# The first scan's input projection as one 32-column matrix, four batches side by side in the TensorE array

## The edit

The 32 columns of one batch's weights (12 rows of `dts`, 8 of `B` and `C`, 12 of zeros) are picked out of the old matrix once, by three VectorE operations. A chunk's projection is issued in one go when its fourth batch is ready: four matmuls, each into its own 32 columns of the array and 32 rows of the PSUM tile, with no accumulation between them. The tile has 128 rows, and its split works on all 128. The rows are ordered by batch, so each batch's 12 rows and 8 rows are stored by DMAs of their own, eight a chunk where there were two, and the scan's loads of `dt0` take 4 groups of 3 rows where they took 12 rows in a row.

```diff
--- before.py
+++ after.py
@@ -249,6 +249,12 @@
         for i in range(2):
             self.nc.vector.tensor_tensor(self.G[f"conv{i}"][:], bcast(self.in_w[i][:], 3), self.dw[i][:],
                                          ALU.mult).then_inc(self.conv_made, 1)
+        whole, each = self.G["l0_xproj"][:, 0, :], self.G["xproj"]
+        self.nc.vector.tensor_copy(each[:, 0:K4 * R0].rearrange("d (k r) -> d k r", r=R0),
+                                   whole[:, 0:B * K4 * R0].rearrange("d (k b r) -> d k b r", b=B, r=R0)[:, :, 0]).then_inc(self.conv_made, 1)
+        self.nc.vector.tensor_copy(each[:, K4 * R0:K4 * R0 + 2 * K4],
+                                   whole[:, 64:DI].rearrange("d (q b) -> d q b", b=B)[:, :, 0]).then_inc(self.conv_made, 1)
+        self.nc.vector.memset(each[:, K4 * R0 + 2 * K4:32], 0.0).then_inc(self.conv_made, 1)
 
     def dve_make(self, dve):
         nc, G, made, cast = self.nc, self.G, self.made, self.cast
@@ -563,14 +569,14 @@
         x, xn, sq, rs = ([m.sb(f"n_{n}{s}", [P, 2, CS]) for s in range(SLOTS)] for n in ("x", "xn", "sq", "rs"))
         cv = [m.sb(f"a_cv{s}", [P, B, (ROWS + 2) * W]) for s in range(2)]
         z = [m.sb(f"a_z{s}", [DI, B, CH]) for s in range(2)]
-        bc = [m.sb(f"a_bc{s}", [DI, 3, CH], BF16) for s in range(2)]
-        rest = [m.sb(f"a_rest{s}", [DI, CH]) for s in range(2)]
+        bc = [m.sb(f"a_bc{s}", [P, 3, CH], BF16) for s in range(2)]
+        rest = [m.sb(f"a_rest{s}", [P, CH]) for s in range(2)]
         qn = [m.ps(f"n_q{s}", [P, 4, CS]) for s in range(SLOTS)]
 
-        def bank(s, half):
-            return qn[s][0:DI, 2 * half:2 * half + 2, :].rearrange("d a t -> d (a t)")
-
-        q = [bank(3, r) for r in range(2)]
+        def bank(s, half, rows=DI):
+            return qn[s][0:rows, 2 * half:2 * half + 2, :].rearrange("d a t -> d (a t)")
+
+        q = [bank(3, r, P) for r in range(2)]
         norm = Norm(nc, m, G, "n", EPS6, qn, sq, rs)
         zeroed, ready, act_z, proj, hi, left, mid, lo = (
             m.sem(f"a_{n}") for n in ("zeroed", "ready", "act_z", "proj", "hi", "left", "mid", "lo"))
@@ -579,7 +585,7 @@
         conv = Conv(nc, m, "a", G["conv0"], G["c0_in"], G["c0_low"], cv, [bank(1, r) for r in range(2)],
                     [bank(2, r) for r in range(2)])
         weights = Weights(nc, m, D, G, qn[0][:, 0, 0:1], qn[0][0:DI, 0, P:P + DI], qn[0][:, 1:4, :])
-        nst = 16 * (J + 2)
+        nst = 16 * (J + 2 * B)
         block = scope.enter_context(nc.Block())
 
         def slot(n):
@@ -641,8 +647,10 @@
                 if i < 0:
                     return
                 sp.wait_ge(lo, done(i))
-                for name, rows in (("dt0", slice(0, B * K4 * R0)), ("bc0", slice(64, DI))):
-                    sp.dma_start(D[name][:, :, tokens(i)].rearrange("a r t -> r a t"), bc[i % 2][rows]).then_inc(stored[i % 2], 16)
+                for b in range(B):
+                    first, second, third = 32 * b, 32 * b + K4 * R0, 32 * b + K4 * R0 + 2 * K4
+                    sp.dma_start(D["dt0"][:, b, :, tokens(i)].rearrange("a r t -> r a t"), bc[i % 2][first:second]).then_inc(stored[i % 2], 16)
+                    sp.dma_start(D["bc0"][:, :, tokens(i)].rearrange("a (q b) t -> b q a t", b=B)[b], bc[i % 2][second:third]).then_inc(stored[i % 2], 16)
 
             for n in range(SLOTS):
                 load(n)
@@ -687,20 +695,18 @@
                 i, b = u // B, u % B
                 if u == 0:
                     pe.wait_ge(ready, SLOTS)
-                    pe.wait_ge(weights.conv_made, 2)
+                    pe.wait_ge(weights.conv_made, 5)
                 if b == 0:
                     pe.wait_ge(loaded[i % 2], 32 * (i // 2 + 1))
                 conv.products(pe, i % 2, b, u)
 
-            def project(u):
-                i, b = u // B, u % B
+            def project(i):
                 s = i % 2
-                if b == 0:
-                    pe.wait_ge(left, freed(i))
-                pe.wait_ge(act_z, done(u))
-                last = nc.tensor.matmul(q[s], G["l0_xproj"][:, b, :], z[s][:, b, :], start=(b == 0), stop=(b == B - 1))
-                if b == B - 1:
-                    last.then_inc(proj, 1)
+                pe.wait_ge(left, freed(i))
+                pe.wait_ge(act_z, done(B * i + B - 1))
+                for b in range(B):
+                    last = nc.tensor.matmul(q[s][32 * b:32 * b + 32, :], G["xproj"][:], z[s][:, b, :], start=True, stop=True)
+                last.then_inc(proj, 1)
 
             for n in range(AHEAD + 1):
                 if n < AHEAD:
@@ -710,8 +716,8 @@
             for u in range(UNITS + 2):
                 if u < UNITS:
                     convolve(u)
-                if u >= 2:
-                    project(u - 2)
+                if u >= 2 and (u - 2) % B == B - 1:
+                    project((u - 2) // B)
                 if norm_at(u) is not None:
                     centre(norm_at(u))
                 if norm_at(u - 1) is not None:
@@ -884,7 +890,7 @@
         def _(sp):
             def load_dt(k):
                 for g, part in enumerate(X_PARTS):
-                    sp.dma_start(dtx[k][DTR * g:DTR * g + DTR, :], D["dt0"][part, DTR * k:DTR * k + DTR, :]).then_inc(dt_loaded[k], 16)
+                    sp.dma_start(dtx[k][DTR * g:DTR * g + DTR, :], D["dt0"][part, :, R0 * k:R0 * k + R0, :]).then_inc(dt_loaded[k], 16)
                 sp.dma_start(dtx[k][BIAS_ROW:BIAS_ROW + 3, :], D["ones"].broadcast_to([3, T])).then_inc(dt_loaded[k], 16)
 
             def load_z(j):
@@ -1880,14 +1886,14 @@
 
 
 KEPT = [("conv0", [CIN, 3, DI], F32), ("conv1", [CIN, 3, DI], F32), 
-        ("low1", [CIN, DI], F32), ("left1", [C + 1, DI], F32), ("wdt", [DI + 1, P], F32), ("gate64", [64 + C, DI], F32), ("dmat", [DI, DI], F32),
+        ("low1", [CIN, DI], F32), ("left1", [C + 1, DI], F32), ("wdt", [DI + 1, P], F32), ("xproj", [DI, 32], F32), ("gate64", [64 + C, DI], F32), ("dmat", [DI, DI], F32),
         ("seld", [P, 32], F32), ("selc", [P, NS, 32], F32), ("minus1", [P, 1], F32),
         ("ln1", [P, 1], F32), ("out0", [P, J, 2, P], F32), ("out0_bias", [P, 1], F32), ("a1", [P, J, 4], F32)]
 KEPT += [(f"{n}_{i}", s, t) for i in range(2) for n, s, t in
          (("w1", [P, 4, DI], F8), ("w2", [DI, 4, P], F8), ("b1", [DI, 2], F32), ("b2", [P, 1], F32))]
 
 
-SCRATCH = [("xpad", [B, C + 1, H + 2, W], F32), ("z0", [J, P, T], F32), ("dt0", [3, B * K4 * R0, T], BF16),
+SCRATCH = [("xpad", [B, C + 1, H + 2, W], F32), ("z0", [J, P, T], F32), ("dt0", [3, B, K4 * R0, T], BF16),
            ("bc0", [3, 32, T], BF16), ("dtw0", [3, B * R0 + 1, J * K4 * P], BF16), ("y0", [J, P, T], F32), ("x2", [B, C, T], F32),
             ("gate1", [B, DI, T], F32), ("brow", [UNITS, NS, CH], F32), ("dldu", [UNITS, 2, DI, CH], F32),
             ("y1", [B, DI, T], F32)]
```

## What the kernel has to compute

```python
z = jnp.einsum('bchw,dc->bdhw', x, in_w) + in_b[None, :, None, None]
z = jax.lax.conv_general_dilated(z, dw_w, (1, 1), 'SAME', feature_group_count=D_INNER, ...)
z = z + dw_b[None, :, None, None]
z = z * jax.nn.sigmoid(z)
...
xs = jnp.stack([x0, x1, jnp.flip(x0, -1), jnp.flip(x1, -1)], axis=1)
x_dbl = jnp.einsum('bkdl,ked->bkel', xs, x_proj_weight)
dts_r = x_dbl[:, :, :DT_RANK]                      # DT_RANK = 3
Bs = x_dbl[:, :, DT_RANK:DT_RANK + D_STATE]        # D_STATE = 1
Cs = x_dbl[:, :, DT_RANK + D_STATE:]
dts = jnp.einsum('bkrl,kdr->bkdl', dts_r, dt_projs_weight)
```

## Where the time went without the edit

| what | value |
|---|---|
| median of three runs | 1581.51 us (1580.91 to 1585.74) |
| the profiled execution's own time | 1586.61 us |
| its span | 1584.7 us |
| TensorE busy in the span | 1235.0 us (78%) |
| VectorE busy | 1220.5 us (77%) |
| ScalarE busy | 1110.7 us (70%) |
| GpSimd busy | 905.2 us (57%) |

### Its profile

How to read it: one execution, slowest core, us unless ns; L and a number is a source line. 1 busy time by engine, 2 the same in 40 slices (tenths; PEclk the granted TensorE clock), 3 DMA queues, 4 the chain that set the end, 5 groups by cost and what they waited for, 6 DMA issues and landing times. The chain is left out here.

```text
span 1584.7 us, 14386 instructions
## 1 busy us (share of the span) xinstructions
PE 1235.0 (78%) x3822; PEld 436.1 (28%) x3822; DVE 1220.5 (77%) x1226; ACT 1110.7 (70%) x1643; POOL 905.2 (57%) x451
## 2 busy tenths in 40 slices
PE   3899935656554777777898998989989898776995
PEld 2344301111102555422222222222222221112663
DVE  1655638989882777505999999999999999993775
ACT  2677366767642777668888888988889888631664
POOL 2400049999993333227788777887778877750000
PEclk8999955555556999876988789887898978555997
DMA  5444390201002333229777877778777887615572
GB/s 147 118 141 121 98 184 24 106 0 48 6 40 73 95 99 88 75 75 213 183 167 173 191 178 170 171 173 190 174 177 168 177 186 164 147 37 129 121 177 58
DMA packets 136428, 200.53 MB, mean 127 GB/s; under 512 B 26739, under 2 KB 68770, under 8 KB 135564
## 3 DMA queue, kind: packets, MB, share of 16 engines
q1 hardware_dynamic: 133740, 196.15, 51.1%
q10 hardware_dynamic: 2160, 2.61, 0.6%
q0 software_dynamic: 448, 0.85, 0.2%
HBM read 145.93 MB, written 53.63 MB: 126 GB/s over the span
## 5 line engine op out<-in xcount | busy, mean ns | idle before, releaser
L1349 POOL TENSOR_TENSOR m_ub<-m_dlb,m_bt 128x1536 f32<-128x1536 f32 x128 | 440.4, 3442 | 145.7 <-DVE m_h L1703 139.7
L1703 DVE TENSOR_TENSOR_SCAN m_h<-m_qa,m_state,m_ub 128x512 f32<-128x512 f32 x384 | 463.7, 1261 | 53.3 <-POOL m_ub L1349 51.7
L1665 ACT ACTIVATE m_qa<-m_dlb,k_a 128x512 f32<-128x512 f32 x384 | 255.2, 685 | 109.5 <-DVE m_h L1703 104.0
L1714 DVE TENSOR_TENSOR m_g<-m_h,m_qc 128x1536 f32<-128x1536 f32 x128 | 221.7, 1732 | 18.4 <-issue 12.5
L1532 PE MATMUL m_qc<-m_bcr,k_selc 32*128 32x512 f32 x256 | 167.8, 739 | 83.0 <-DVE m_g L1714 82.7
L1074 POOL TENSOR_TENSOR b_u<-b_dl,b_z 128x1024 f32<-128x1024 f32 x48 | 124.4, 2594 | 155.9 <-DMA b_z<-scratch_z 151.5
L1549 PE MATMUL m_qy<-m_g,k_seld 128*32 128x512 f32 x768 | 168.4, 739 | 0.0
L939 PE MATMUL b_qb<-b_bc,k_pack_sel 96*128 96x512 bf16 x96 | 58.9, 613 | 100.7 <-DVE b_u L1021 92.4
L1085 POOL TENSOR_TENSOR b_y<-b_y,b_g 128x1024 f32<-128x1024 f32 x48 | 129.7, 2703 | 3.9 <-DVE b_g L1043 3.9
L1473 PE MATMUL m_qf<-m_cva,k_conv 113*96 113x504 f32 (+1 forms) x192 | 126.0, 808 | 5.0 <-PEq L1105 5.0
L1532 PEld LDWEIGHTS m_qc<-m_bcr,k_selc 32*128 32x128 f32 x256 | 42.9, 209 | 208.4 <-issue 190.0
(11 more groups left out here) (178 smaller groups left out, 2286.5 us busy)
## 6 DMA issues: line engine op xcount, KB each, us to landing
m_dlb<-scratch_dldu SPq DMA_DIRECT2D x128, 384.0 KB, 9.7
m_bt<-scratch_brow SPq DMA_DIRECT2D x128, 256.0 KB, 5.9
scratch_dldu<-m_dldu SPq DMA_DIRECT2D x32, 384.0 KB, 4.9
scratch_z<-a_z SPq DMA_DIRECT2D x24, 256.0 KB, 6.0
b_z<-scratch_z SPq DMA_DIRECT2D x3, 2048.0 KB, 11.8
scratch_y<-b_y SPq DMA_DIRECT2D x12, 512.0 KB, 2.6
c_y<-scratch_y SPq DMA_DIRECT2D x16, 384.0 KB, 3.4
scratch_gate<-m_gt SPq DMA_DIRECT2D x32, 192.0 KB, 4.8
```

Source lines behind the costliest of these rows:

```text
L1349: nc.gpsimd.tensor_tensor(ub[k % 3][:], dlb[u % 2][:, J:2 * J, :], bcast(bt[u % 2][:, n, :], J), ALU.mult).then_inc(ub_ready, 1)
L1665: nc.scalar.activation(q_a[:, j, :], dlb[u % 2][:, j, :], ACT.Exp, scale=G["a1"][:, j, n:n + 1]).then_inc(da, 1)
L1703: nc.vector.tensor_tensor_scan(h[k % 3][:, j, :], q_a[:, j, :], ub[k % 3][:, j, :], state[:, k % NS, j:j + 1], ALU.mult, ALU.add).then_inc ...
L1714: nc.vector.tensor_tensor(g[k % 2][:], h[k % 3][:], bcast(q_c[:], J), ALU.mult).then_inc(read, 1)
```

## Timing with the edit

Run time stayed within half a per cent, down by 0.27%.

Over 18 runs of each, the changed kernel took 1578.51 us (median; 1572.24 to 1584.04) and the kernel before 1582.03 us (1576.88 to 1585.74). The ratio is 0.9973, 95% interval 0.9960 to 0.9986: faster by 0.27%, or some 4 us where 15 had been forecast.

What follows compares the result with a forecast made beforehand. The prediction took TensorE to bound the first phase between about 60 and 180 us. Its sum was 19 - 2.5 (stores) - 0.6 (VectorE operations) - 1 (waits) = 15 us won, so 1566.5 us, range 1561 to 1575.

Steps and rivals of the forecast that it cites:

- The projection's own cost: Front phase: a chunk's eight projection passes cost about 3.5 us and would take some 1.1 us in separate 32-column groups.
- The gain per chunk where TensorE bounds: Front phase, about 60 to 180 us: what TensorE sheds, the phase sheds too, 2.4 us less a chunk.
- a split on 128 rows costs what it costs on 96: Evictions of the projection in the front phase: cost the same on 128 rows as on 96.
- VectorE's 12 to 13 us: Front phase, about 60 to 180 us: VectorE's work in each stretch of 20 us, beside a fully busy TensorE.
- 19 us over eight chunks: Front phase: the saving of 2.4 us a chunk holds in all eight chunks, 19 us.
- the 1 us allowed for waits: Front phase: as chunks shrink from some 19.5 to 17 us, ScalarE has little slack; 1 us given back.
- What the end gives back: Last chunk, before the scan can load: six more store issues that nothing hides add about 2.5 us.
- The small VectorE operations: Ahead of the first convolution: three small VectorE operations give back about 0.6 us.
- The strongest way to the other side: Projection calls do not overlap, additional stores and slower re-ordered loads stay: 1585 us; slower by over 0.3% had chance 0.04.

## Review

### Why the prediction was wrong

A pitch is the time from one chunk's last projection matmuls to the next chunk's; eight chunks have seven. The changed kernel was profiled twice. The prediction said that TensorE's relief is the phase's relief: 2.4 us in each of eight chunks, 19 us, less 2.5 for store issues, 0.6 for VectorE operations at the start and 1 for waits, 15 us in all. Measured were about 4 (ratio 0.9973, interval 0.9960 to 0.9986), outside the range. The main cause: the 2.25 us a chunk that four matmuls side by side do save were gained in the first five of the eight chunks only, about 11 us. In the last three TensorE waited for others instead (1.4 to 1.8, 2.7 and 3.6 us), and these chunks together with the end of the phase gave back 6 to 7 us. With two of these places repaired, by one store a chunk and by spreading a block of VectorE work, the kernel took 1572.22 us (ratio 0.9942, 0.9919 to 0.9965).

- **The projection's own cost: right.** Eight passes were forecast at 1.1 us and took 1.07; all 64 passes fell from 32.7 to 9.5 us busy. The Trainium skill, page "TensorEngine Tiling (Array Packing)", section "Key Properties", states that tiles of the array can load weights and multiply in parallel, and its section "Theoretical Speedup" gives up to 4x for a dimension of 32 or less. The trace agrees: 32.7 / 9.5 is 3.4. The old cost was put a little high: it was given as 3.5 us from four passes in 1.88 us (which would be 3.76), while the 2.25 us that a pitch fell and the 1.07 us of the new group make 3.3.
- **The gain per chunk where TensorE bounds: right.** The pitch fell from 19.5 to 17.25 us in four pitches, 9.0 us, and the first chunk's last projection came 1.8 us earlier where the starts were alike (the second profile). ScalarE's 16.79 of 20 us did not stop it. That a split on 128 rows costs what it costs on 96 came true as well: one ScalarE eviction took 0.58 us in both. (VectorE's 12 to 13 us were misread: its stretch from 100 to 120 us has 11.64. Nothing hangs on it.)
- **"19 us over eight chunks": the step that failed.** The last three pitches together became 0.7 us (first profile) and 1.1 us (second) longer, where the forecast had some 7 to be won. They were not bounded by TensorE alone any more once it was relieved, and the 1 us allowed for waits, with ScalarE in mind, was the only term for that:
  - In the fifth pitch TensorE waited 1.4 to 1.8 us for image rows: their load needs a store that now stood behind eight others in the queue. With one store a chunk the pitch fell from 16.1 and 16.5 to 14.65 us.
  - In the sixth a block of 3.8 us of VectorE work, that makes weights for later phases, made TensorE wait for 2.73 us. Before, TensorE had 5.9 us of its own work from the block's start on, two projections among it; now it had 3.4. The six passes behind the pause ran mostly at the lower clock, 4.29 us in place of 2.79. This is the largest single loss: with the block dealt out over five units the pitch fell from 19.5 to 15.5 us and the kernel took 1572.55 us in place of 1578.43.
  - The seventh, 11.4 us before, stayed at 11.1 to 11.5. It ends with the last projection, which starts when the last batch's SiLU is ready. TensorE waited 3.59 us for that in place of 1.52: what its matmuls saved there became waiting.
- **What the end gives back: mis-sized.** The sum had 2.5 us for store issues and nothing for the loads. From the last projection to the first load it took 3.0 to 4.2 us more. The issues are 2.7 us of that in the first profile and 3.5 in the second (some took 1.0 to 1.3 us, not 0.3). Some 0.8 us more come from the last projection, where eight passes stand behind the last wait, at the lower clock, in place of two: 1.93 us in place of 1.10. Against that the first load came some 0.6 us sooner behind the last store's issue. The loads cost 1.9 to 2.2 us. The storage half of the change by itself made the kernel before slower by 4.3 us (ratio 1.0042, 1.0024 to 1.0060); the loads in groups of three rows alone, put into the kernel before (its stores keep the old order, so the scan gets other rows than it needs, with the same work), account for 1.7 us in the trace. The forecast named slower loads, but only among the reasons for the other side.
- **The small VectorE operations: smaller than forecast.** They take 0.25 us, from 34.13 us on, and TensorE was then waiting for image rows until 37.16 us, so no cost of theirs shows.
- **The strongest way to the other side did not come.** It had the four calls not overlapping; they did overlap. Its second half, the stores and loads, was true: with them alone in the kernel before the first scan operation came 5.3 us later, counted from the last projection.

The account of the second profile, whose start was like that of the profile before: 1.8 (first chunk) + 9.0 (four pitches) - 1.1 (three pitches) - 6.0 (stores and loads) = 3.7 us, and the first scan operation came 3.7 us earlier. Behind it nothing was seen to be given back. From the first scan operation to the end the two profiles of the changed kernel took 1353.3 and 1356.2 us, and two with the old matmuls (the storage half alone, the loads alone) 1355.3 and 1354.3. Only the profile of the kernel before, a run 4.6 us over its median, took 1360.0; the second layer's scan phase was 700.2 us there and 693 to 697 us in the seven others.

### What to carry to other kernels

A phase in which one engine is always busy gives its relief through only as far as the next wait behind it lies, so go chunk by chunk and look at the odd ones: the chunk with an extra block of work on another engine, and the last ones, which drain. When a layout is changed for the sake of a matmul, price its stores and loads where nothing hides them, issues included; here they took back 5 to 6 us of the 11 that the matmuls saved. And a gain of a few microseconds at the front has to be judged by repeated runs, or by stretches of several traces, never by two spans.

### What the runs showed of the hardware

VectorE and GpSimd operations got in each other's way at the start of the front phase, and the profiles in which GpSimd came first had the first chunk's last projection 2.3 to 2.6 us later. In the kernel before, GpSimd began first:

```profile
45.95 1.45 POOL L202 CAST dt_part<-dtw 13x1536 bf16<-13x1536 f32 x1 [35.27 <-DMA xp<-in_l_xdt]
...
46.29 5.14 DVE L539 SCALAR_TENSOR_TENSOR a_acc<-a_low,k_pack_d,a_acc 96x504 f32<-96x504 f32 x2
...
47.48 3.41 POOL L199 TENSOR_TENSOR dtw<-dtw,dt_part 13x1536 f32<-13x1536 f32 x1
```

and in the changed kernel's first profile VectorE did:

```profile
45.09 2.60 DVE L545 SCALAR_TENSOR_TENSOR a_acc<-a_low,k_pack_d,a_acc 96x504 f32<-96x504 f32 x2
...
45.32 1.83 POOL L202 CAST dt_part<-dtw 13x1536 bf16<-13x1536 f32 x1 [34.63 <-DMA xp<-in_l_xdt]
```

Two tap operations of VectorE take 1.51 us when GpSimd is silent, 2.60 when the first of them started before GpSimd's and 5.14 when it started behind. The four profiles with the late start (two with the change's matmuls, two without them) had the first chunk's last projection at 68.96 to 71.49 us, the four with the early one (three with, one without) at 65.94 to 68.52; of like kernels the pairs are 68.96 and 66.34, and 70.77 and 68.52. No run changed the order alone, so this is read from the traces and not tested. The Trainium skill, page "SBUF — State Buffer", section "SBUF: two separate sides", states that a VectorE operation with two SBUF inputs and a GpSimd operation that reads SBUF share a port pair as an exclusive lock, held for a whole instruction, and that the one that starts later is blocked entirely. The trace agrees: these tap operations read two SBUF tiles and take some 0.75 us each. In the kernel before, the second of them began at 47.98, behind GpSimd's operation of 47.48, took 3.45 us and ended 0.5 us behind its end. In the changed kernel the first tap ran undisturbed, and the cast that began behind it took 1.83 us in place of 1.45. Whether the change makes one order more frequent was not measured.

The granted clock fell behind a pause of 2.7 us in both profiles of the changed kernel: it was at its higher level of 2.4 GHz before it and at 1.2 GHz for a few microseconds behind it (0.55 as a mean of 169 to 172 us), so that the pause cost 4.2 us in all (2.73 of waiting and 1.5 in six passes; these passes took 4.29 us in the first profile and 3.86 in the second, 2.79 without a pause). With the VectorE block spread out, the pause was gone, twelve passes ran in 5.36 us, and the pitch was 4.0 to 4.4 us shorter.

Six loads that take the same bytes in four groups of three rows, in place of twelve neighbouring rows, were issued in 3.96 us in place of 2.33, with the number of issues unchanged (3.94 us where nothing else was changed).
